# Feed-forward layer norm: squares added up on GpSimd in f32 instead of by a product per tile on TensorE

**Profile.** One profiled execution on the slowest core, in us unless ns is written; L12 is line 12 of the kernel. 1 busy time (PEld: TensorE's weight loads), 2 busy tenths in 40 slices (PEclk: granted clock), 3 DMA queues, 4 the chain that ended last, 5 costly groups with the idle time before them and its releaser, 6 DMA issues. The chain is left out here.

```text
span 3055.7 us, 51982 instructions; the slowest of 8 cores (3012.4 to 3055.7 us)
## 1 busy us (share of the span) xinstructions
PE 2509.2 (82%) x13834; PEld 1196.3 (39%) x13834; DVE 1520.3 (50%) x2932; ACT 902.8 (30%) x1968; POOL 365.8 (12%) x1032
## 2 busy tenths in 40 slices
PE   7245899999999988878764848878788869999998
PEld 7222445544554533323221324434344423334343
DVE  3421434423433435545442827767677776457543
ACT  2111234433433320000000435545455535303520
POOL 1120000000000000000000113323233210011001
PEclk9997899999999979888887969999899989999999
DMA  6485568765954678999999372252423364245332
GB/s 214 176 185 139 109 138 163 140 133 133 175 123 118 127 158 155 176 187 192 192 180 317 102 158 83 84 118 84 118 84 104 124 210 147 89 165 200 118 120 101
DMA packets 131583, 445.99 MB, mean 146 GB/s; under 512 B 16340, under 2 KB 22100, under 8 KB 110184
## 3 DMA queue, kind: packets, MB, share of 16 engines
q0 software_dynamic: 31312, 188.76, 33.2%
q1 hardware_dynamic: 96552, 241.31, 24.0%
q10 hardware_dynamic: 3456, 12.58, 1.3%
HBM read 530.42 MB, written 71.57 MB: 197 GB/s over the span
## 5 line engine op out<-in xcount | busy, mean ns | idle before, releaser
L510 PE MATMUL psum<-mix_w,mix_hr 128*128 x1472 | 388.3, 412 | 113.8 <-DMA mix_w<-w2l 63.9
L510 PE MATMUL psum<-mix_w,mix_xgT 128*128 x1472 | 357.9, 387 | 15.5 <-DMA mix_w<-w1l 15.3
L1073 DVE TENSOR_TENSOR mix_acc<-mix_acc,psum 128x512 f32<-128x512 f32 x322 | 221.5, 688 | 218.3 <-PE psum L510 217.3
L510 PEld LDWEIGHTS psum<-mix_w,mix_hr 128*128 128x128 bf16 x1472 | 148.0, 103 | 340.4 <-issue 246.6
L1014 DVE COPY mix_hst<-psum 128x512 bf16<-128x512 bf16 x184 | 78.1, 425 | 362.8 <-PE psum L851 362.1
L1692 PE MATMUL psum<-xn,l1ffn_wq 128*128 128x512 bf16 x1024 | 234.9, 383 | 9.7 <-DVE l1ffn_wq L1764 9.7
L1723 PE MATMUL psum<-l1ffn_wq,l1ffn_h_g 128*128 128x512 bf16 x1024 | 232.1, 380 | 0.4 <-DVE l1ffn_s1s L1837 0.2
L1156 ACT ACTIVATE mix_h<-psum 128x512 bf16<-128x512 f32 x184 | 109.9, 597 | 352.3 <-PE psum L880 346.0
L510 PEld LDWEIGHTS psum<-mix_w,mix_xgT 128*128 128x128 bf16 x1472 | 138.9, 99 | 156.5 <-issue 29.5
L1117 ACT ACTIVATE mix_P<-psum,mix_nm 128x384 bf16<-128x384 f32 (+2 forms) x256 | 141.8, 559 | 152.0 <-DVE mix_nm L982 113.9
L1764 DVE SCALAR_TENSOR_TENSOR l1ffn_wq<-l1ffn_wf,thr_s,l1ffn_lo 128x1024 bf16<-128x1024 f32 x128 | 164.5, 1285 | 13.7 <-DVE l1ffn_lo L1762 0.5
(11 more groups left out here) (238 smaller groups left out, 3863.1 us busy)
## 6 DMA issues: line engine op xcount, KB each, us to landing
mix_w<-w1l POOLq DMA_DIRECT2D x64, 1024.0 KB, 36.5
mix_w<-w2l POOLq DMA_DIRECT2D x64, 1024.0 KB, 23.7
l1ffn_wf<-wfl SPq DMA_DIRECT2D x64, 512.0 KB, 4.5
l1ffn_wf<-wpl SPq DMA_DIRECT2D x64, 512.0 KB, 3.5
mix_hr<-h_sc SPq DMA_DIRECT2D x88, 256.0 KB, 34.9
h_sc<-mix_hst SPq DMA_DIRECT2D x40, 512.0 KB, 2.6
mix_xg<-xnT_sc SPq DMA_DIRECT2D x16, 1024.0 KB, 17.9
l1attn_tab<-rot SPq DMA_DIRECT2D x64, 256.0 KB, 3.7
```

The costliest lines, as they stand in the source:

```text
L510: it = self.e.matmul(out, lhsT, ap, **kw)
L1073: e.tensor_add(a, a, ps).then_inc(ve.sem, ve.mark(("acc", s, u)))
```

**Timings so far.**

| | before |
|---|---|
| time, median of 3 runs | 3068.58 us (3067.48 to 3196.51) |
| the profiled execution | 3057.27 us, span 3055.7 us on its slowest core |
| PE busy | 2509.2 us, 82% |
| DVE busy | 1520.3 us, 50% |
| ACT busy | 902.8 us, 30% |
| POOL busy | 365.8 us, 12% |
| last stage (l1ffn) | about 2490 to 3056 us of the span |

**Task.**

```python
def _L1_ffn_ref(x, W_fc, ln_w, ln_b, W_proj):
    ...
    def layernorm(x, w, b, eps=LN_EPS):
        mu = jnp.mean(x, axis=-1, keepdims=True)
        var = jnp.mean((x - mu) ** 2, axis=-1, keepdims=True)
        return (x - mu) * jax.lax.rsqrt(var + eps) * w + b
    h = jnp.einsum('btd,hd->bth', x, absmean(W_fc))    # 1024 -> 4096 features
    h = jax.nn.gelu(h, approximate=False)
    h = layernorm(h, ln_w, ln_b)
    return jnp.einsum('bth,dh->btd', h, absmean(W_proj))
```

**Modification.** GpSimd now adds each tile of squares to an f32 sum `qs` of its half (128x512; the first tile of a group is copied), 64 operations for each group. TensorE leaves out the product with `one_b` for each tile and makes one per half and group at the end, from `qs`, with `one_b` in f32. ScalarE waits for GpSimd in place of TensorE before it writes a buffer of squares again, and `scale`, which writes over the Gelu in place, now waits for the square as well. The additions stand ahead of the output stores in GpSimd's program for the first group, and between the stores of the first and of the second group for the second.

```diff
@@ -1587,7 +1587,8 @@
     xs = [st.buf("xs%d" % s, 512, F32) for s in range(8)]
     lnwb = st.buf("lnwb", 32 * 33)
     one_a = st.buf("one_a", 33)
-    one_b = st.buf("one_b", 33)
+    one_b = st.buf("one_b", 33, F32)
+    qs = [st.buf("qs%d" % s, 512, F32) for s in range(2)]
     strow = st.buf("strow", 1024, F32, 33)
     nmsd = st.buf("nmsd", 8 * 33, F32)
     tot = st.buf("tot", 2, F32)
@@ -1600,7 +1601,7 @@
     m3 = mv.rearrange("p (i two) -> p i two", two=2)
     n3 = nmsd.rearrange("p (i f) -> p i f", f=33)
 
-    pe, ve, se = st.sig("pe"), st.sig("ve"), st.sig("se")
+    pe, ve, se, po = st.sig("pe"), st.sig("ve"), st.sig("se"), st.sig("po")
     fld = [st.dma("f%d" % s) for s in range(NS)]
     xld = [st.dma("x%d" % s) for s in range(8)]
     ost = [st.dma("out%d" % s) for s in range(8)]
@@ -1637,9 +1638,24 @@
                 e.wait_ge(ost[s].sem, ost[s][k - 8])
             e.dma_start(xs[s], place(k, K.x_sc)).then_inc(xld[s].sem, xld[s].mark(k))
 
+        def squares(g):
+            for n in range(32):
+                for hf in range(2):
+                    e.wait_ge(se.sem, se[("sq", g, n, hf)])
+                    if n == 0 and g:
+                        e.wait_ge(pe.sem, pe[("st", g - 1, 31, hf)])
+                    own(e, po)
+                    s = sq[(2 * n + hf) % 3]
+                    if n == 0:
+                        e.tensor_copy(qs[hf], s).then_inc(po.sem, po.mark(("qs", g, n, hf)))
+                    else:
+                        e.tensor_add(qs[hf], qs[hf], s).then_inc(po.sem, po.mark(("qs", g, n, hf)))
+
         for k in range(8):
             load(k)
         for b in range(0, 32, 4):
+            if b % 16 == 0:
+                squares(b // 16)
             for k in range(b, b + 4):
                 e.wait_ge(ve.sem, ve[("y", *EV[k])])
                 e.dma_start(place(k, K.out), xs[k % 8]).then_inc(
@@ -1655,10 +1671,11 @@
                 e.wait_ge(se.sem, se[("h", g, n, hf)])
                 if n == 0 and g:
                     e.wait_ge(ve.sem, ve[("y", g - 1, 1, 1, hf)])
-                e.matmul(K.ps[4 + hf][0:33, :], one_a, hs(n, hf), start=(n == 0), stop=False)
-                e.wait_ge(se.sem, se[("sq", g, n, hf)])
-                e.matmul(K.ps[4 + hf][0:33, :], one_b, sq[(2 * n + hf) % 3], start=False,
-                         stop=(n == 31)).then_inc(pe.sem, pe.mark(("st", g, n, hf)))
+                mm = e.matmul(K.ps[4 + hf][0:33, :], one_a, hs(n, hf), start=(n == 0), stop=False)
+                if n == 31:
+                    e.wait_ge(po.sem, po[("qs", g, n, hf)])
+                    mm = e.matmul(K.ps[4 + hf][0:33, :], one_b, qs[hf], start=False, stop=True)
+                mm.then_inc(pe.sem, pe.mark(("st", g, n, hf)))
 
         def correct(g, hf, q):
             if (hf, q) == (0, 0):
@@ -1766,6 +1783,7 @@
 
         def scale(g, n):
             e.wait_ge(pe.sem, pe[("st", g, n, 1)])
+            e.wait_ge(se.sem, se[("sq", g, n, 1)])
             h = h_g[:, n * 1024:(n + 1) * 1024]
             own(e, ve)
             e.tensor_single_scalar(h, h, K.lnw[:, n:n + 1], ALU.mult).then_inc(
@@ -1865,7 +1883,7 @@
                     e.activation(hs(n, hf), K.ps[2 * (n % 2) + hf], AF.Gelu).then_inc(
                         se.sem, se.mark(("h", g, n, hf)))
                     if m >= 3:
-                        e.wait_ge(pe.sem, pe[("st", g, (m - 3) // 2, (m - 3) % 2)])
+                        e.wait_ge(po.sem, po[("qs", g, (m - 3) // 2, (m - 3) % 2)])
                     own(e, se)
                     e.activation(sq[m % 3], hs(n, hf), AF.Square).then_inc(
                         se.sem, se.mark(("sq", g, n, hf)))
```

**Forecast.** TensorE was taken to set the first matrix's pace, with GpSimd and VectorE excluding each other after the change. The 3068.6 us of before plus 19 us (0.3 us a step) gave 3087 us, range 3040 to 3145 us.

**After the run.** The kernel needs nearly the same time, 0.49% more.

The kernel after takes 3086.63 us (median of 9 runs, 3077.4 to 3191.28) against 3068.58 us (median of 9, 3059.29 to 3240.7): a ratio of 1.0049, 95% interval 1.0026 to 1.0072, so it is slower by about 15 us, and well within 2%.

A forecast was written before the change was run, and what follows sets the result against it.

The forecast's parts named there:

- The gain from the removed products: TensorE, first matrix: 128 products at 0.226 us removed, 29 us; step from 4.52 to 4.07 us; kernel about 23 us less.
- The length of an addition: GpSimd, two additions of 128x512 in each step: estimated 1.3 us each, 2.6 us together, fitting into 4.07 us alone.
- That the two engines exclude each other: GpSimd's additions and VectorE's operations in the same step, on the same memory: they exclude each other, given 65 in 100.
- What the exclusion costs a step: First matrix: 2.6 us of GpSimd and 2.5 us of VectorE need 5.1 us a step, more than 4.52 before.
- full exclusion: The 64 steps of the first matrix: 0.6 us more each, 37 us in all, part of it absorbed.
- The likeliest case: First-matrix steps: exclusion partly absorbed by weight tiles made well ahead; 0.3 us a step, 19 us.
- one of two ways: GpSimd delays ScalarE, so TensorE, through three square buffers; or VectorE's sum copies come late at second matrix's seventh step; unsized.
- The allowance of 6 us: Four added f32 products and, at each group's end, a wait for the last square and addition: 6 us together.
- The way to the other side: GpSimd and VectorE hardly disturb each other: 29 us less the 6 us show, about 3045 us; no chance of its own given.

The follow-up runs named there:

- memsets of about the same length: Kernel after with each GpSimd addition replaced by a memset of 128x1344 f32, which reads nothing; 3048.11 us (one execution), last stage 554.3 us.
- the four kernels of the experiments: Kernel after with 32-column additions (3041.43 us), sums copied by ScalarE (3040.86), or memsets for additions (3048.11); kernel before with unused GpSimd additions beside its products (3077.5).

**Why the prediction was right, and which step of it was off.**

**The main cause.** The kernel is 0.49% slower because GpSimd's additions and VectorE's operations exclude each other, and VectorE's lag reaches TensorE through two short copies. With the additions cut to 32 of 512 columns and every wait kept, the last stage, the one that was changed, took 550.3 us (mean of the cores) against 585.4 us in the kernel after and 572.7 us before. So the change is a gain of 22.4 us and a loss of 35.1 us. Of the loss, 32.0 us reached TensorE through one place: with the two copies of the sums moved from VectorE to ScalarE, the stage took 553.4 us although VectorE was held up just as much. In the profile of the kernel after, the two waits for these copies (20.8 and 3.4 us) and the lower clock behind them (about 4.5 and 3.4 us) add up to 32.1 us.

**The gain from the removed products.** A product of squares per tile and half is gone from TensorE. The prediction took 0.226 us for each of 128 products, 29 us, less 6 us for the f32 products and the last addition: 23 us. Measured was 22.4 us with the short additions. A step fell from 4.52 to 4.10 us; 4.07 was forecast. Right, with one loss inside it that was not foreseen: GpSimd's first copy of group 1 stands behind four stores and four loads in its program, ScalarE waited 7.8 us for it, and two of TensorE's steps took 4.1 us more on the slowest core.

**The length of an addition.** It was estimated at 1.3 us, from a memset of 3509 ns for 4096 columns and three passes. The shortest measured is 1.15 us, the mean 1.43 us with its waits. Right in size, by a rough argument. The Trainium skill, page GPSIMD Engine Reference, section Elementwise — side-by-side cycle accounting, gives about 2.6 cycles an element for an operation with two inputs; at the 1.2 GHz of its worked example this makes an estimate of 1.11 us for 512 columns, and this trace agrees (1.15 us).

**That the two engines exclude each other.** It was given 65 in 100 and is shown: beside the additions VectorE's operations took 1539, 986 and 1020 ns, beside additions of 32 columns 1287, 763 and 486 ns. The Trainium skill, page SBUF — State Buffer, section Who interferes with whom, says that an operation of VectorE with two SBUF inputs contends with a GpSimd operation that reads SBUF and not with one that only writes it, and that VectorE's two-port modes, which a `tensor_scalar` can enter, contend with GpSimd. The runs agree: beside memsets of about the same length the two-input operation kept its 1289 ns, while the two operations with one tensor input took 1016 and 700 ns. Which mode these two ran in no run shows.

**What the exclusion costs a step.** The prediction added up 2.6 us of additions and 2.5 us of VectorE's work to 5.1 us a step, more than the 4.52 us of before, and so priced full exclusion at 37 us. The shortest lengths measured add up to 4.8 us, and a round of VectorE took mostly 4.25 us (4.4 on the mean of the first 18 of group 0), because each engine's work begins 0.14 to 0.20 us ahead of the other's recorded end, some 0.7 us in a round. That is less than a step of before. So full exclusion did not lengthen TensorE's step as the sum has it; the pair only falls behind a step of 4.10 us.

**How the exclusion reaches the end.** Here a step failed. The likeliest case was worked out as 0.3 us more a step, by ScalarE waiting for a free buffer of squares or by a lag of VectorE, and it said that part is absorbed because VectorE's weight tiles are made well ahead. But for a few the steps did not grow: they took 4.10 us, and ScalarE waited only 10.5 us in all for GpSimd, 7.8 us of it for the late first copy. The lag was not absorbed either. In group 0 VectorE converts 18 weight tiles before its first `scale` (the product of a tile of Gelu and the norm's weight); that `scale` came 39.4 us after the first hidden product before the change and 59.2 us after it. From there VectorE's round of at least 4.25 us in most cases, against TensorE's 4.10 us, caught nothing up while GpSimd was adding, where it had had 2 us of idle time a step before. TensorE then stood for 20.8 us in group 0 and 3.4 us in group 1 at the seventh step of the second matrix. The prediction had named this place, but as one of two ways and without a number of its own.

**The clock.** It was not in the sum. The granted clock fell from 1.00 to the lower level (1.2 GHz) during the wait of 20.8 us, 0.64 on its mean, and was 0.85 on the mean of the next 30 us, some 4.5 us more; behind the wait of 3.4 us it was 0.51 for 7 us, 3.4 us more. With the copies on ScalarE the second matrix of group 0 ran at 0.99, and took 147.4 us in place of 172.4.

**The sum.** 3087 us was forecast and 3086.63 us measured, which is closer than the argument deserves and in part luck. The 3087 us are the 3068.6 us of before plus 19 us (0.3 us a step over the old step); against the 23 us of gain that puts 42 us down for the exclusion, where the stage shows 35. The allowance of 6 us for the f32 products and the end of each group was left out of that sum; with it the same argument gives about 3094 us. The stages ahead of the change, whose code is the same, also began the last stage 18 us later on the mean of the cores in the profiled executions. The stage difference of 12.7 us and the interval of the ratio (8 to 22 us on 3069 us) agree with each other. What moved the earlier stages is open; in the four kernels of the experiments, with the same code there, the last stage began 1 to 10 us later than before on the mean.

**The way to the other side.** It was 3045 us, 23 us less than before, for engines that hardly disturb each other. With short additions the kernel took 3041.4 us, with the copies on ScalarE 3040.9 us. The kernel before timed beside them took 3060.4 us, so the ratios of 0.9944 and 0.9949 stand for some 17 and 16 us less.

**What to carry to other kernels.**

Work moved to an engine that looks free can slow another one that it excludes; add up the busy times of both in one step, and compare the sum with the step that the change leaves, not with the old one. Here the sum (4.8 us) was an upper bound: the round took 4.25 us. Then ask what stands behind the slowed engine's queue: a short operation that others wait for (here two copies of 0.67 us) should not stand behind work that has no hurry, and an engine that does not wait for anything has no room left to catch up. Where new work stands in the queue of its own engine matters as well: GpSimd's first copy of group 1, behind stores and loads, cost the slowest core 4.1 us. A gain and a loss of 20 to 35 us can hide in a difference of 13, so compare the parts of the stage one by one.

**What the runs showed of the hardware that was not expected.**

- Time in which an engine is shut out is recorded as duration, not as idle time: VectorE's busy time in the last stage rose from 319 to 416 us with the same instructions on the same shapes.
- What is shut out depends on what the other engine does: beside memsets that only write, the two-input operation kept 1289 ns (1539 beside additions), the one-input f32 operation took 1016 ns (986 beside additions, 753 undisturbed) and the one-input bf16 operation 700 ns (1020 beside additions, 486 undisturbed).
- The turns overlap a little in the record: VectorE's work, counted back from its end, began 0.20 us ahead of an addition's recorded end (124 of 128 cases), an addition's 0.14 us ahead of the end of VectorE's (65 of 65).
- An addition of only 32 columns on GpSimd took 0.24 us at the shortest and 0.46 us on average, and hardly disturbed VectorE (1287, 763 and 486 ns).
- After 20.8 us of idle TensorE the granted clock was 0.85 on average over the next 30 us, and small f32 products took 349 ns where 248 ns had been usual. After 3.4 us of idle time it was 0.51 for 7 us.
